# Eight slots for adjacency blocks behind the scores, x in paced parts, the last chunk normalised in halves

**Profiler page.** The page is one execution under the profiler, slowest core; times in us unless marked ns, Lnnn a source line. Parts: engine busy times, 40 slices in busy tenths (PEclk is TensorE's granted clock), DMA queues, the critical chain, the costliest instruction groups (busy, mean ns, idle before and its releaser), DMA issues.

```text
span 2816.6 us, 23480 instructions
## 1 busy us (share of the span) xinstructions
PE 2566.4 (91%) x8068; PEld 1499.7 (53%) x8068; DVE 2102.0 (75%) x2264; ACT 1143.4 (41%) x1261; POOL 837.9 (30%) x654
## 2 busy tenths in 40 slices
PE   0457989999999999996899999999999999999998
PEld 0123434444445656554577776777767676344444
DVE  5888877666534867558999999999999999133366
ACT  0000000000003655447777887787878876000000
POOL 0000000000000000000555554455554554666760
PEclk9779999999999999999899999999999999999999
DMA  9999988776636445551244444444444444999995
GB/s 370 389 394 411 384 336 345 284 326 275 285 140 223 151 178 181 207 181 51 90 165 165 157 165 142 158 165 148 159 155 165 149 164 165 373 359 358 361 342 191
DMA packets 116965, 662.40 MB, mean 235 GB/s; under 512 B 14192, under 2 KB 31088, under 8 KB 41328
## 3 DMA queue, kind: packets, MB, share of 16 engines
q1 hardware_dynamic: 95776, 627.28, 58.6%
q0 software_dynamic: 10352, 24.66, 2.7%
q10 hardware_dynamic: 10720, 8.98, 1.0%
HBM read 652.48 MB, written 8.39 MB: 235 GB/s over the span
## 4 chain that ended last, share of the span: by engine, by line
PE 52%; issue 33%; DVE 6%; POOL 4%; ACT 3%; DMA 1%; DVEq 0%; POOLq 0%; ACTq 0%
PE pp L869 13%; PE pp L810 9%; PE gb L796 7%; PE gb L798 7%; PE gb L797 7%; POOL rows L600 4%; DVE cand L1067 2%; DVE cand_at L1079 2%; PE pp L864 2%; PE pp L865 2%; PE pp L863 2%; ACT y L663 1%; DMA a_tail<-adjb 1%; ACT aggT L663 1%; ACT gb L655 1%
## 5 line engine op out<-in xcount | busy, mean ns | idle before, releaser
L947 DVE TENSOR_TENSOR acc<-acc,ring 128x2048 f32<-128x2048 f32 x202 | 463.0, 2292 | 153.8 <-DMA ring<-adjb 151.3
L1067 DVE MAX8 cand<-y 128x8 f32<-128x2048 f32 x224 | 511.3, 2282 | 86.6 <-ACT y L663 85.9
L663 ACT ACTIVATE y<-gb 128x1024 f32<-128x1024 f32 x448 | 458.3, 1023 | 277.7 <-PE gb L798 246.6
L655 ACT ACTIVATE gb<-sqb 128x1024 f32<-128x1024 f32 x512 | 526.8, 1029 | 16.5 <-PE gb L825 0.3
L796 PE MATMUL gb<-zTh 128*128 128x512 f32 x1024 | 497.3, 486 | 34.6 <-ACT gb L655 34.5
L1079 DVE FIND_INDEX8 cand_at<-cand,y 128x8 uint32<-128x2048 f32 x224 | 511.7, 2284 | 0.3 <-issue 0.3
L798 PE MATMUL gb<-zTh,zTl 128*128 128x512 f32 x1024 | 406.8, 397 | 0.0
L797 PE MATMUL gb<-zTl,zTh 128*128 128x512 f32 x1024 | 405.0, 395 | 0.0
L869 PE MATMUL pp<-a_tail,ycur 128*128 128x512 f32 x896 | 389.4, 595 | 5.3 <-DMA a_tail<-adjb 5.2
L754 PE MATMUL gb<-ring,y 128*128 128x512 f32 x704 | 325.9, 618 | 51.4 <-ACT d_all L620 27.4
L561 POOL TENSOR_TENSOR ring_low<-ring,ahigh 128x1024 fp32r<-128x1024 f32 x144 | 344.6, 2393 | 11.6
(11 more groups left out here) (116 smaller groups left out, 2023.8 us busy)
## 6 DMA issues: line engine op xcount, KB each, us to landing
ring<-adjb SPq DMA_DIRECT2D x452, 1024.0 KB, 5.1
a_tail<-adjb SPq DMA_DIRECT2D x112, 1024.0 KB, 7.1
aggT<-adjb SPq DMA_DIRECT2D x26, 1024.0 KB, 12.7
ycur<-x SPq DMA_DIRECT2D x8, 512.0 KB, 6.2
yw_table<-xw_g POOLq DMA_DIRECT2D x8, 512.0 KB, 4.1
rows<-yw_table,nb_all POOLq DMA_INDIRECT x256, 5.3
out<-y_out ACTq DMA_DIRECT2D x8, 512.0 KB, 5.1
xw_g<-xT POOLq DMA_DIRECT2D x7, 512.0 KB, 4.2
```

Source lines behind the costliest of these rows:

```text
L655: act.activation(gb[:, 2 * h:2 * h + 2, :].rearrange("p a b -> p (a b)"), sqb[:, cols], ACT.Copy).then_inc(seeded, 1)
L663: act.activation(keys_of(e)[:, h * HW:(h + 1) * HW], gb[:, 2 * h:2 * h + 2, :].rearrange("p a b -> p (a b)"), ACT.Copy).then_inc(half_read ...
L947: dve.tensor_tensor(acc[:], slots1[before] if k == 1 else acc[:], slots1[slot], ALU.add).then_inc(rows_added, 1)
L1067: dve.max(best, keys_of(e)).then_inc(knn_step, 1)
```

**Old kernel.**

- median of 3 runs: 2810.53 us (2809.55 to 2811.93)
- profiled execution: 2818.43 us, span 2816.6 us
- granted TensorE clock, mean: 0.971
- TensorE (PE) busy: 2566.4 us, 91%
- VectorE (DVE) busy: 2102.0 us, 75%
- ScalarE (ACT) busy: 1143.4 us, 41%
- GpSimd (POOL) busy: 837.9 us, 30%
- HBM read, over the span: 652.48 MB, 235 GB/s
- stretch 2390 to 2740 us: DMA share, moved: 0.94 to 1.01, 340 to 372 GB/s
- stretch 2490 to 2690 us: PE busy: 50.00 of each 50 us

**Task.**

```python
def lap_mul(A, x):
    d = 1.0 / sqrt(sum(A, axis=-1))
    return d[:, None] * (A @ (d[:, None] * x))
z = leaky_relu(lap_mul(A, x) @ W1 + b1, 0.1)
d2 = maximum(sq[:, None] + sq[None, :] - 2.0 * (z @ z.T), 0.0)      # sq = sum(z * z)
S = exp(-sqrt(d2 + 1e-10) / 2.0)
S = where(rank of S in its row < 4, S, 0.0)                          # 4 nearest rows
out = layernorm(x + lap_mul(S + A, x) @ W2 + b2)                     # eps 1e-5
```

**Change tried.**

- Behind the scores the blocks go round eight slots: the three of ring2, filled while the scores run, and five in a_tail.
- The transposed x of the last group is loaded by GpSimd into xw_g during the scores; xt_last and its load are gone. TensorE multiplies one block before it uses it.
- ScalarE asks for the four parts of gsum one by one, each behind a number of finished sums, the first behind the store of the table. The x of the next group is asked for eight blocks into a group in place of four, during the scores too.
- The last chunk is completed, multiplied by W2, normalised and stored in two halves of 512 rows.

```diff
--- before.py
+++ after.py
@@ -100,7 +100,8 @@
     STEPS = NG * GT
     HEAD = HEAD_STEPS * STEP_BLOCKS
     BLOCKS = STEPS * STEP_BLOCKS
-    SLOTS_TAIL = 4
+    SLOTS_TAIL = 8
+    PIECES = GT + 1
 
     order = list(range(NG - EARLY, NG)) + list(range(NG - EARLY))
     early_tiles = range((NG - EARLY) * GT, NT)
@@ -274,7 +275,6 @@
         nb_ready = sem("nb_ready")
         xg_loaded = [sem(f"xg_loaded{k}") for k in range(2)]
         xtg_loaded = sem("xtg_loaded")
-        xt_last_loaded = sem("xt_last_loaded")
         psx_ready = sem("psx_ready")
         yw_done = sem("yw_done")
         yw_stored = sem("yw_stored")
@@ -354,9 +354,8 @@
         sr = maker(right)
         gsum = y1
 
-        a_tail = sr("a_tail", [P, SLOTS_TAIL, WB], F32, "right")
+        a_tail = sr("a_tail", [P, SLOTS_TAIL - R2, WB], F32, "right")
         rows4 = sr("rows4", [P, 2, 4 * KNN, D], F32, "right")
-        xt_last = sr("xt_last", [P, GT * P], F32, "right")
         ofin = sr("ofin", [P, 2, IBS, BLK], F32, "right")
         b2b = sr("b2b", [P, D], F32, "right")
         s_c = sr("s_c", [P, 2, 4 * KNN], F32, "right")
@@ -384,9 +383,14 @@
             if n < HEAD:
                 return ring2[:, n % R2, :], a_loaded[n % R2], 16 * (n // R2 + 1)
             use, k = divmod(n - HEAD, SLOTS_TAIL)
-            return a_tail[:, k, :], tail_loaded[k], 16 * (use + 1)
-
+            return a_tail[:, k - R2, :] if k >= R2 else ring2[:, k, :], tail_loaded[k], 16 * (use + 1)
+
+        assert HEAD % R2 == 0
         CONSTS = 8
+
+        def piece(j):
+
+            return (j * GT, GT) if j < GT - 1 else (NT - GT + (j - GT + 1) * TPB, TPB)
 
         def keys_of(e):
 
@@ -450,9 +454,16 @@
                     sp.wait_ge(prod_ready, (p - 1) * GT * IBS + IBS)
                 sp.dma_start(ycur[:, p % 2], x_t[:, g * GT:(g + 1) * GT, :]).then_inc(xg_loaded[p % 2], 16)
 
-            def load_a(n, slots, since):
-                if n - since >= slots:
-                    block_consumed(n - slots)
+            def load_a(n):
+                use, k = divmod(n - HEAD, SLOTS_TAIL)
+                if n < HEAD + R2:
+                    if n >= R2:
+                        block_consumed(n - R2)
+                elif use == 0:
+                    if k == R2:
+                        sp.wait_ge(gram_ready, 2 * SCANS)
+                else:
+                    block_consumed(n - SLOTS_TAIL)
                 s, i = divmod(n, STEP_BLOCKS)
                 c, b = divmod(i, BPG)
                 slot, landed, _ = a_slot(n)
@@ -463,16 +474,13 @@
 
             sp.wait_ge(p2_rows, LONE)
             for n in range(R2):
-                load_a(n, R2, 0)
+                load_a(n)
             sp.wait_ge(zl_done, NB)
             sp.wait_ge(sqb_done, NB)
             load_x(0)
             load_x(1)
-            for n in range(R2, HEAD):
-                load_a(n, R2, 0)
-            sp.wait_ge(gram_ready, 2 * SCANS)
-            for n in range(HEAD, BLOCKS):
-                load_a(n, SLOTS_TAIL, HEAD)
+            for n in range(R2, BLOCKS):
+                load_a(n)
 
         @block.gpsimd
         def _(pool):
@@ -579,7 +587,7 @@
                             row_parts(p)
                     if e == table_scan[p] + 4:
                         store_table(p)
-                    if e == table_scan[p] + 7 and p < NG - 2:
+                    if e == table_scan[p] + 7:
                         load_xt(p + 1)
                 for n in range(HEAD):
                     if in_parts(n) and e == scan_of_unit(n * TPB) - LEAD:
@@ -694,13 +702,16 @@
                     if e == group_ends[p] + (2 if p == 0 else 3):
                         exp_group(p)
             act.wait_ge(gram_ready, 2 * SCANS)
-            act.dma_start(xt_last[:], xT[:, order[NG - 1] * GT * P:(order[NG - 1] + 1) * GT * P]).then_inc(xt_last_loaded, 16)
             exp_group(NG - 1)
 
             act.dma_start(b2b[:], b2.partition_broadcast(P)).then_inc(b2_loaded, 16)
             act.wait_ge(quarter_free, SCANS)
             act.wait_ge(prod_ready, HEAD // BPG + IBS)
-            for k in range(NQ):
+            act.wait_ge(yw_stored, 16 * NG)
+
+            def load_sums(k):
+                if k:
+                    act.wait_ge(gsum_done, 4 * k)
                 tiles = slice(k * NT // NQ, (k + 1) * NT // NQ)
                 act.dma_start(gsum[:, k * QW:(k + 1) * QW].rearrange("p (t f) -> p t f", f=D), x_t[:, tiles, :]
                               ).then_inc(gx_loaded[k], 16)
@@ -714,18 +725,23 @@
                                          scale=d2_all[:, t:t + 1])
                 ins.then_inc(ycur_tail, 1)
 
+            load_sums(0)
             scaled_tail(NG - 2)
+            load_sums(1)
+            load_sums(2)
             scaled_tail(NG - 1)
+            load_sums(3)
 
             act.wait_ge(pool_consts, CONSTS + 1)
 
-            for q in range(GT):
-                act.wait_ge(var_ready, q + 1)
-                act.activation(sd[:], mv[:, :, 1], ACT.Sqrt, bias=eps_c[:]).then_inc(sd_ready, 1)
-                act.wait_ge(y_ready, q + 1)
-                act.dma_start(out_t[:, q * GT:(q + 1) * GT, :], y_out[:, q % 2]).then_inc(y_stored[q % 2], 16)
+            for j in range(PIECES):
+                first, n = piece(j)
+                act.wait_ge(var_ready, j + 1)
+                act.activation(sd[:, 0:n], mv[:, 0:n, 1], ACT.Sqrt, bias=eps_c[:]).then_inc(sd_ready, 1)
+                act.wait_ge(y_ready, j + 1)
+                act.dma_start(out_t[:, first:first + n, :], y_out[:, j % 2, 0:n]).then_inc(y_stored[j % 2], 16)
             for par in range(2):
-                act.wait_ge(y_stored[par], 16 * (GT // 2 + 1))
+                act.wait_ge(y_stored[par], 16 * (len(range(par, PIECES, 2)) + 1))
 
         @block.tensor
         def _(pe):
@@ -876,13 +892,10 @@
                 for jt in range(TPB):
                     a_unit(n, jt)
 
-            def x_w2(p, banks, xt=xw_g):
-                if p < NG - 1:
-                    pe.wait_ge(xtg_loaded, 16 * (p + 1))
-                else:
-                    pe.wait_ge(xt_last_loaded, 16)
+            def x_w2(p, banks):
+                pe.wait_ge(xtg_loaded, 16 * (p + 1))
                 for k in range(GT):
-                    mm = pe.matmul(banks[:, k // TPB, (k % TPB) * D:(k % TPB + 1) * D], xt[:, k * P:(k + 1) * P],
+                    mm = pe.matmul(banks[:, k // TPB, (k % TPB) * D:(k % TPB + 1) * D], xw_g[:, k * P:(k + 1) * P],
                                    w2[:], start=True, stop=True)
                 mm.then_inc(psx_ready, 1)
 
@@ -905,17 +918,19 @@
             assert in_table is None
 
 
+            a_block(HEAD)
             pe.wait_ge(half_ready, 2 * SCANS)
-            x_w2(NG - 1, gb[:, 2:4, :], xt_last)
-
-            for n in range(HEAD, (NG - 1) * GT * STEP_BLOCKS):
+            x_w2(NG - 1, gb[:, 2:4, :])
+
+            for n in range(HEAD + 1, (NG - 1) * GT * STEP_BLOCKS):
                 a_block(n)
 
 
-            def last_product(q, par):
-                pe.wait_ge(ofin_ready, IBS * (q + 1))
+            def last_product(q, cs):
+                par = q % 2
+                pe.wait_ge(ofin_ready, IBS * q + max(cs) + 1)
                 pe.wait_ge(fin_step, q + 1)
-                for c in range(IBS):
+                for c in cs:
                     for it in range(TPB):
                         mm = pe.matmul(gb[:, 2 * par + c, it * D:(it + 1) * D],
                                        ofin[:, par, c, it * P:(it + 1) * P], w2[:], start=True, stop=True)
@@ -924,9 +939,11 @@
             for q in range(GT):
                 for i in range(STEP_BLOCKS):
                     if i == BPG and q:
-                        last_product(q - 1, (q - 1) % 2)
+                        last_product(q - 1, range(IBS))
+                    if i == STEP_BLOCKS - 1 and q == GT - 1:
+                        last_product(q, [0])
                     a_block(((NG - 1) * GT + q) * STEP_BLOCKS + i)
-            last_product(GT - 1, 1)
+            last_product(GT - 1, [1])
 
         @block.vector
         def _(dve):
@@ -1174,35 +1191,35 @@
                 dve.tensor_tensor(ofin[:, par, c, :], aggT[:, ds(q * (IBS * BLK) + c * BLK, BLK)],
                                   pp[:, par, c, :], ALU.add).then_inc(ofin_ready, 1)
 
-            def norm(q, par):
-
-                at = q * 2
-                dve.wait_ge(fin_ready, q + 1)
-                dve.wait_ge(gsum_done, 2 * q + 4)
-                if q > 0:
-                    dve.wait_ge(y_ready, q)
-                for i in range(GT):
-                    t = q * GT + i
-                    ins = dve.scalar_tensor_tensor(out=res[:, i, :],
-                                                   in0=gb[:, 2 * par + i // TPB, i % TPB * D:(i % TPB + 1) * D],
-                                                   scalar=d2_all[:, t:t + 1], in1=gsum[:, t * D:(t + 1) * D],
-                                                   op0=ALU.mult, op1=ALU.add)
```

(42 more changed lines are left out.)

**Effect.** About level: a run takes 0.27% less time than it did.

The changed kernel took 2803.18 us (median of 11 runs, 2799.22 to 2809.63), the kernel before 2811.69 us (median of 11 runs, 2807.94 to 2818.13). The ratio is 0.9973, 95% interval 0.9962 to 0.9984: 7.6 us faster, between 4.5 and 10.7. The change helps, by about half of the 13.5 us that were forecast from 2810.5.

The account below looks back on a forecast made before the run. TensorE was taken to bound behind the scores, with gathers beside it and DMA almost full. 15.4 - 1.1 + 0.3 = 14.6 us, less 1 us for remaining DMA waits, gave 2797 us, range 2790 to 2804.

Parts of the forecast that it names:

- TensorE's gain: Behind the scores, on TensorE's path: the wait, slow products, first blocks and late blocks together make 15.4 us.
- 5.6 us wait for the transposed x: After the last score: TensorE's 5.6 us wait for xt_last goes, as a block already landed is multiplied there.
- 1.8 us of slow products behind that wait: Sixteen small products behind the wait for xt_last: 3.75 us against 1.78 without a wait, about 1.8 us more.
- 1 us in the first blocks: First two blocks behind the wait for xt_last: perhaps 1 us, read as the price of a slow clock after idling.
- 7.0 us of waits for blocks: Six chains between 2404.28 and 2452.52 took 48.2 us, not 41.2; eight slots with x in parts should hide the loss.
- waits for blocks, for which the forecast took off 1 us: Allowance on the 14.6 us sum: 1 us taken off for DMA waits that remain.
- The reading of the slow products as a slow clock: Small products and first two blocks after xt_last: about 1.8 and perhaps 1 us, read as slow clock after idling.
- One attribution of it: Between 2404.28 and 2452.52: the 7.0 us lost coincide with 4 MB of x asked for at once.
- The step that failed: GpSimd's gathers move up about 14 us, start unmoved; TensorE's 4.9 us wait near the end may grow by 1 us.
- The other way that the prediction named: Eight loads in flight delay gathered rows; VectorE holds TensorE up four times or more: about 2816 us.
- The two halves of the last chunk: At the end: halving saves half of a 2.07 us product, pays a second ScalarE round trip; about 0.3 us gained.

**Why the change gained half of what was predicted.**

**The main cause: the gathers of GpSimd became the chain that sets the end.** TensorE reached the last group 15.5 us sooner behind the scores (298.3 us after the last copy of scores, before 313.8), and gave 7.0 us of it back, since it then waited 1.7 and 10.2 us for sums of gathered rows where it had waited 4.9. With half of the gathers left out of the changed kernel TensorE reached the last group at the same 298.3 us, both waits went, and the time fell from 0.9973 to 0.9929 of the kernel before, by 12 us. With all gathers, but the first of them 5.6 us sooner (the loads of blocks from the eighth on held until the table was stored, and a table load of ScalarE out of the way), the long wait fell from 10.2 to 5.3 us; the time of that kernel, 0.9961, is too near to 0.9973 to be told from it.

**TensorE's gain was forecast right, at 15.4 us.** Its terms were a 5.6 us wait for the transposed x, 1.8 us of slow products behind that wait, 1 us in the first blocks and 7.0 us of waits for blocks. All appear: the wait of 5.6 us is gone, sixteen products took 1.95 us where they took 3.75, and the blocks up to the last group took 8.0 us less, with chains 6.87 us apart. (The forecast's own figures for the products, 3.75 less 1.78, make 2.0 and not 1.8; from their start to the next block it was 3.55 us against 1.78, so that 1.8 is what came.) Of waits for blocks, for which the forecast took off 1 us, none was left. The reading of the slow products as a slow clock holds by the granted clock: from 2385 to 2390 us, behind 5.6 us of idling, it was 0.50 of full speed before, the lower of the two levels of 1.2 and 2.4 GHz, and 1.00 after, with no idling.

**One attribution of it was only partly right.** The 7.0 us lost to late blocks were put down to 4 MB of x asked for at once, which slots and pacing together should hide. Pacing x alone, with four slots, brought TensorE 2.7 us and left the time where it was (ratio 0.9992, 0.9977 to 1.0008): short waits then lay all along the stretch, where the DMA engines had been busy 97 to 99% in the kernel before. With half of the gathers left out of the kernel before, TensorE came 4.2 us sooner. By these two traces x and the gathers each had a part in the loss. That eight slots alone would remove it was not run.

**The step that failed: the gathers "can move up by about 14 us", from a start that "does not move", so that TensorE's wait "stays and may grow by 1 us".** TensorE's waits for sums grew by 7.0 us. The 15.1 us that GpSimd had waited did go, but the sum of step 14, for which TensorE waits, began 352.8 us after the last copy of scores before and 344.6 us after, only 8.3 us sooner:

| term | us |
|---|---|
| GpSimd's waits for sums, gone | -15.1 |
| first gather, 21.4 us after the copy before, 24.8 after | +3.4 |
| first to 240th gather without those waits, 309.3 before, 313.9 after | +4.6 |
| from the 240th gather to the sum, 7.0 before, 5.8 after | -1.2 |
| sum | -8.3 |

With the start and the length of before the sum would have begun after 337.8 us. TensorE's product starts 12.8 us behind the begin of that sum, and after 345.1 us when nothing holds it (the changed kernel with half of the gathers), so it would have waited about 5.6 us, close to the forecast. What undid the forecast is that the gathers started later and took longer.

The +3.4 has two parts. 1.1 us came with the change: the store of the table, behind which the gathers stand, was issued 15.0 us after the copy where it was 13.9. The reason is a table load of ScalarE (1.28 us) for the square root: before, it ran while ScalarE waited for VectorE; with the DMA issue ahead of it gone, it ran behind the wait. Putting another DMA issue in that place brought back both the order and the 13.9 us. The Trainium skill, in ScalarE: Activation LUTs, section What ACT_TABLE_LOAD costs, gives about 1283 ns for such a load, and the trace agrees with 1.28 us.

The other 2.3 us are the store itself, 9.9 us from its issue to the first gather where it was 7.5. Loads of blocks slow it: with the eighth load held until the store had landed it was 5.4 us, with half of the bytes 6.1. The Trainium skill says, in DMA: Bandwidth & Descriptors, section Issuing engines are not separate DMA queues, that transfers of all issuing engines run on the same 16 DMA engines and interleave; the traces agree in that GpSimd's store landed sooner when SyncE's loads were held or halved. But that the change made it slower is not shown. The kernel before with half of the gathers left out has the same instructions up to the first gather, and there the store took 11.0 us and the first gather came after 24.9 us. The kernel before hid such a delay, since its gathers waited for sums further on; the changed kernel does not.

The +4.6 is not shown to belong to the change either. 1.3 us of it lies in two gaps, behind gathers 113 and 225, which took 6.6 and 7.0 us from start to start after the change and 5.7 and 6.7 before. The same stretch of gathers took, without waits, 310.2 us with four slots and x in parts, 309.2 us with eight slots and the earlier start, and 315.3 us in the changed kernel with the last chunk whole. The pace of 1.25 us a gather stayed when half of the bytes were gone, while the two gaps shrank to 5.2 and 3.2 us. So of the 8.0 us by which start and stretch grew, 1.1 have a shown cause; the cause of the rest stays open between the eight loads in flight and the difference from one execution to the next.

**The other way that the prediction named is not what happened.** It was that eight loads in flight delay the gathered rows at each step and TensorE is held four times or more. VectorE's waits for rows did grow, from 10.3 us in three to 40.6 in nine, and a block for a_tail took 13.3 us from its issue to landing where it had taken 7.0 (medians from 2395 to 2700 us). But TensorE was held by sums of gathered rows twice, and the rows of the 240th gather landed 5.7 us after its issue, against 6.9 before. The sums were late because the gathers were issued late.

**The end was forecast with the wrong sign.** The two halves of the last chunk were to save 0.3 us and cost 0.5: the end took 23.4 us in the changed kernel, 22.9 before, and 22.9 with the chunk whole again. The forecast counted half a product as half its time, 1 us, and that is what the first half took at the full clock (1.05 us). But VectorE was the engine that bound there; it finishes the first half before it can complete the second, TensorE waits 4.7 us, and the second half's product then takes 2.07 us at a granted clock of 0.50, as long as the whole one took at 1.00.

Together, in the traces: 15.5 us won by TensorE, 7.0 given back in waits for sums, 1.2 won in the stretch behind the long wait (16.96 us against 18.14 to the next product), 0.3 lost between the first products of the last group beside the waits, 0.5 lost at the end: 8.9 us, as the traces show, where the medians show 8.5. The forecast of 2797 us missed by 6.

**What to carry to other kernels.**

When the engine on the critical path moves up, each engine that feeds it becomes a chain with a start and a length of its own: sum its start, its issues and its gaps, and compare that with the new time at which its result is wanted. The waits that go are also what hid every delay of that chain. Here they hid that the first gather can start 3.5 us later from one trace to another, and without them such a delay reaches the end; so give the start and the length of the chain a range, from more traces than one. A removed instruction can change where a table load falls, so look at what sat behind a wait and what will now run behind it.

**What the runs showed of the hardware.**

- GpSimd issues one indirect DMA of 128 rows in 1.25 us (0.94 and a pause of 0.30), the same with half of the other traffic gone. Behind the 113th, and again 112 further on behind the 225th, the next began only 5.2 to 7.5 us later, in every trace with all gathers and all bytes. It shrank to 5.2 and 3.2 us with half of the bytes to move. With half of the gathers left out, where GpSimd had stood waiting for 10.9 us just ahead of the 113th, the next one came 1.58 us behind it. What the gap waits for no run showed.
- A ScalarE table load of 1.28 us ran ahead of its wait when a DMA issue stood between the wait for the scores and that for VectorE, and behind the second wait when none did (four traces with the issue, four without). The cause of that order was not tried further.
- TensorE's sixteen small products took 1.95 us without idling ahead of them, 3.75 after 5.6 us of it, 3.78 after 4.9 us, and 3.39 after 10.2 us. The granted clock was 0.60 of full speed from 2736 to 2740 us and 1.00 from there on behind the wait of 10.2 us, and 0.50 and 0.78 in the two stretches of 4 us behind the wait of 4.9 us (2744 to 2752 us). The 32 records behind them took 13.74 and 14.52 us. The longer wait was not the dearer one.
